# Sums over channels added on VectorE with one float32 matmul each, and the six-bank key round in one tile only

### Which function is being tuned?

```python
xn = _layernorm(x)                       # x: (8, 8192, 1024), LN over channels
return x + attn_ref(xn) + ffn_ref(xn)

def attn_ref(x):                         # RWKV-v4 block, E = 1024
    h = _ln(x)
    h1 = _time_shift(h)
    xk, xv, xr = (h * m + h1 * (1.0 - m) for m in (tm_mix_k, tm_mix_v, tm_mix_r))
    wkv = _wkv(xk @ tm_Wk, xv @ tm_Wv, -jnp.exp(time_decay), time_first)   # scan over time
    x = x + jax.nn.sigmoid(xr @ tm_Wr) * wkv @ Wo
    h = _ln(x)                           # the second normalization
    h1 = _time_shift(h)
    xk, xr = (h * m + h1 * (1.0 - m) for m in (cm_mix_k, cm_mix_r))
    kc = jnp.square(jax.nn.relu(xk @ cm_Wk))             # 1024 -> 4096, "key blocks"
    return x + jax.nn.sigmoid(xr @ cm_Wr) * (kc @ cm_Wv) # 4096 -> 1024, "value"

def ffn_ref(x):                          # ternary weights, 1024 -> 4096 -> 1024
    h = jax.nn.gelu(x @ _ternary(W1).T + b1, approximate=False)
    return h @ _ternary(W2).T + b2
```

### What was edited?

Three places change. The sums of the second norm in steady tiles leave their place between wo and w2 and become the beginning of the lane that applies the norm, in `ln2_hidden`, given out among the w2 blocks: VectorE adds the eight bfloat16 chunks, two at a time, into a float32 row of 2 x 512, folds its halves, and one float32 matmul with ones sums over the partitions. The sum of squares of the first norm is done in the same way for tiles j > 4. And the round that computes the first six key blocks side by side in six banks, part by part as the mixed chunks come ready, is left to tile 0; tiles 1 to 3 compute key blocks one after the other, each after the whole mix.

```diff
+    def chunk_sums(total, parts, ready, *free):
+
+        tok = DVE(lambda v: v.tensor_add(total, parts[0], parts[1]), ready, *free)
+        yield 1220.0
+        for part in parts[2:]:
+            tok = DVE(lambda v, part=part: v.tensor_add(total, total, part), tok, ready)
+            yield 1220.0
+        tk["summed"] = DVE(lambda v: v.tensor_add(total[:, 0:NT], total[:, 0:NT], total[:, NT:2 * NT]), tok)
+        yield 750.0
+
+    def sum_partitions(total):
+
+        bk = short_bank()
+        tok = PE(lambda t: t.matmul(pb[bk][:], ones_f[:], total[:, 0:NT], start=True, stop=True),
+                 [tk["summed"], *bank_free[bk]])
+        ln.pos += 900.0
+        return bk, tok
@@ ln0_stats
-        bk2 = short_bank()
         sqv = sq[:].rearrange("q a n -> q (a n)")
-        for c in range(EC):
-            t6 = PE(lambda t, c=c: t.matmul(pb[bk2][:], ones_bf[:], ck(sqv, c), start=c == 0, stop=c == EC - 1),
-                    [s, *bank_free[bk2]] if c == 0 else (), inc=c == EC - 1)
-        ln.pos += BLOCK_NS
+        if j > LAG:
+            yield from chunk_sums(TT[:, 2, :], [sqv[:, p * 1024:(p + 1) * 1024] for p in range(4)], s, tk.get("mixed"))
+            yield -2500.0
+            bk2, t6 = sum_partitions(TT[:, 2, :])
+        else:
+            bk2 = short_bank()
+            for c in range(EC):
+                t6 = PE(lambda t, c=c: t.matmul(pb[bk2][:], ones_bf[:], ck(sqv, c), start=c == 0, stop=c == EC - 1),
+                        [s, *bank_free[bk2]] if c == 0 else (), inc=c == EC - 1)
+            ln.pos += BLOCK_NS
@@ after ln2_stats
+    def ln2_hidden(t, ev, s):
+
+        yield -2500.0
+        for i, (src, ready) in enumerate(((xn[t % 2], ev), (xk2, s))):
+            yield from chunk_sums(TT[:, i, :], [src[:, p * 1024:(p + 1) * 1024] for p in range(4)], ready,
+                                  *tt_free, tk.get("mixed"), tk.get("sq_free"))
+            if i == 0:
+                yield -2500.0
+                bk1, s1 = sum_partitions(TT[:, 0, :])
+        yield -2500.0
+        bk2, s2 = sum_partitions(TT[:, 1, :])
+        yield from ln2_apply(t, s1, s2, bk1, bk2)
@@ tiles 0 to 3
-        gates = channel_stage(t, range(EC if t == LAG - 1 else EC - LATE), first, every, hooks, True)
+        gates = channel_stage(t, range(EC if t == LAG - 1 else EC - LATE), first, every, hooks, t == 0)
@@ steady tiles
-        lane2 = ln2_stats(t, ev, s)
+        lane2 = ln.start(0, ln2_hidden(t, ev, s))
```

### Where does the old version spend its time?

The page is one execution under the profiler, slowest core; times in us unless marked ns, Lnnn a source line. Parts: engine busy times, 40 slices in busy tenths (PEclk is TensorE's granted clock), DMA queues, the critical chain, the costliest instruction groups (busy, mean ns, idle before and its releaser), DMA issues.

```text
span 5052.5 us, 63792 instructions; the slowest of 8 cores (5035.6 to 5052.5 us)
## 1 busy us (share of the span) xinstructions
PE 4804.2 (95%) x21922; PEld 2154.2 (43%) x21922; DVE 2593.8 (51%) x3424; ACT 2133.8 (42%) x3436; POOL 430.0 (9%) x807
## 2 busy tenths in 40 slices
PE   4598988899999999999999999999999999999999
PEld 1233433344444444444444444444444444444444
DVE  7766667665555555455555545545564554230111
ACT  2444765663425444343544434354443434342111
POOL 0001111121010000001000000100001000000111
PEclk9899999999999999999999999999999999999999
DMA  7579788997474565647455564645657465566775
GB/s 170 141 181 264 240 258 253 280 307 242 168 230 165 187 201 174 224 159 230 158 191 197 173 227 167 218 165 196 198 169 228 168 192 183 170 188 195 228 224 179
DMA packets 273339, 1021.40 MB, mean 202 GB/s; under 512 B 34432, under 2 KB 34560, under 8 KB 267008
## 3 DMA queue, kind: packets, MB, share of 16 engines
q1 hardware_dynamic: 194112, 706.83, 42.3%
q0 software_dynamic: 78768, 310.43, 21.1%
q10 hardware_dynamic: 144, 0.07, 0.0%
HBM read 916.52 MB, written 127.93 MB: 207 GB/s over the span
## 4 chain that ended last, share of the span: by engine, by line
PE 89%; DMA 4%; DVE 3%; issue 2%; ACT 2%; POOL 0%; DVEq 0%; SPq 0%; ACTq 0%; POOLq 0%
PE pb L334 85%; PE pb L348 1%; DMA rb<-w2t 1%; PE pb L804 1%; PE pb L398 1%; PE pb L808 1%; DVE xr L434 0%; DMA ra<-wkvr 0%; DVE TT L429 0%; DMA ra<-zwkvr 0%; DVE xn L785 0%; DMA rb<-cwk 0%; DMA rb<-zcwk 0%; DMA rb<-cwv 0%; ACT RC L838 0%
## 5 line engine op out<-in xcount | busy, mean ns | idle before, releaser
L334 PE MATMUL pb<-big,rb 128*128 128x512 bf16 x8192 | 1798.8, 379 | 5.3 <-DMA rb<-cwv 3.5
L334 PE MATMUL pb<-xk,rb 128*128 128x512 bf16 x8000 | 1752.5, 380 | 35.1 <-ACT RC L838 32.2
L334 PEld LDWEIGHTS pb<-big,rb 128*128 128x128 bf16 x8192 | 801.6, 98 | 974.8 <-issue 11.0
L334 PEld LDWEIGHTS pb<-xk,rb 128*128 128x128 bf16 x8000 | 783.9, 98 | 989.3 <-issue 54.4
L838 ACT ACTIVATE RC<-pb 128x512 f32<-128x512 f32 x512 | 301.6, 589 | 715.3 <-PE pb L334 665.7
L721 ACT ACTIVATE big<-pb,vecs_s 128x512 bf16<-128x512 f32 x512 | 346.8, 686 | 568.7 <-PE pb L334 568.5
L753 DVE SCALAR_TENSOR_TENSOR RO<-pb,vecs_s,RO 128x512 f32<-128x512 f32 x128 | 95.9, 749 | 582.5 <-PE pb L334 395.1
L334 PE MATMUL pb<-xk,ra 128*128 128x512 bf16 x1024 | 255.2, 394 | 92.4 <-DVE xr L434 63.4
L840 ACT ACTIVATE big<-RC 128x512 bf16<-128x512 f32 x512 | 322.5, 630 | 47.0
L543 DVE TENSOR_TENSOR_SCAN W<-wdec,carry,pb 128x512 f32<-128x512 f32 x128 | 163.6, 1278 | 329.6 <-PE pb L334 329.6
L880 DVE TENSOR_TENSOR RO<-pb,RC 128x512 f32<-128x512 f32 x113 | 78.0, 690 | 476.7 <-PE pb L334 476.7
(11 more groups left out here) (104 smaller groups left out, 3991.5 us busy)
## 6 DMA issues: line engine op xcount, KB each, us to landing
rb<-zw1t SPq DMA_DIRECT2D x256, 512.0 KB, 3.9
rb<-zw2t SPq DMA_DIRECT2D x256, 512.0 KB, 5.5
rb<-zcwk SPq DMA_DIRECT2D x240, 512.0 KB, 4.7
rb<-zcwv SPq DMA_DIRECT2D x240, 512.0 KB, 6.4
ra<-zwkvr SPq DMA_DIRECT2D x120, 768.0 KB, 7.2
resS<-RO POOLq DMA_DIRECT2D x128, 256.0 KB, 5.9
rb<-w1t POOLq DMA_DIRECT2D x64, 512.0 KB, 8.1
rb<-w2t POOLq DMA_DIRECT2D x64, 512.0 KB, 9.3
```

What stands on the lines that cost most here:

```text
L334: tok = PE(lambda t, k=k: t.matmul(pb[bank][:], slot[:, col + k * 128:col + (k + 1) * 128], rhs[k], start=start and k == 0, stop=stop and ...
```

### How long did it take before?

| quantity | before |
|---|---|
| time, median of 3 runs | 5076.27 us (5054.06 to 5753.14) |
| profiled execution's own time; its span | 5054.1 us; 5052.5 us |
| TensorE (PE) matmul busy | 4804.2 us, 95% |
| VectorE (DVE) busy | 2593.8 us, 51% |
| ScalarE (ACT) busy | 2133.8 us, 42% |
| chain that ended last, by engine | PE 89%, DMA 4%, DVE 3%, issue 2%, ACT 2% |
| granted TensorE clock, by core | 0.977 to 0.984 |

### What did the forecast say?

TensorE was taken as the bound, busy 95% of the span: about 50 us out of steady tiles, 10 us back for waits, 5 us from tiles 1 to 3, so about 45 us off some 5060: 5015 us, range 4980 to 5055.

### Did it help?

Run time went down by 0.69%.

| quantity | before | after |
|---|---|---|
| time, undisturbed executions | 5054.1 to 5076.3 us | 5023.7 to 5032.4 us |
| ratio to before, 95% interval | | 0.9931 (0.9912 to 0.995) |
| profiled execution; its span | 5054.1 us; 5052.5 us | 5032.4 us; 5030.4 us |
| mean of the eight cores' spans, profiled | 5045.0 us | 5011.2 us |
| PE / DVE / ACT busy (slowest core) | 4804.2 / 2593.8 / 2133.8 us | 4777.6 / 2743.9 / 2136.2 us |

The change saves 0.7%. The forecast was 5015 us, 0.9% under its own base of 5060 us. The median over all executions (5295.5 us after) is not used, since many of them, before and after alike, were disturbed by a lowered clock on one die or both; ratios are of undisturbed runs.

A forecast was written before the change was run, and what follows sets the result against it.

The forecast's parts named there:

- What a steady tile loses and gains: Steady tiles: second norm's TensorE work and wait out, two float32 matmuls in, 3.2 us a tile; first norm 1.1 us.
- 0.5 us for a new wait: Steady tiles: allowance in case the last mix ends after the last value block, 0.5 us a tile.
- 0.6 us each: Second norm's two float32 matmuls in a steady tile: TensorE time for each, from recorded 633 ns against 394 ns.
- shrinks to about nothing: Steady tiles: 21 us between last mix and key blocks vanish; mix 10 to 15 us later, value blocks 4.4 us earlier.
- just about: Steady tiles: if the mix ends after the last value block, the receptance group's 5.2 us barely hides it.
- 5 us were set aside: Last tile, without a receptance group to hide the mix: 5 us of TensorE waiting allowed.
- The strongest way to slower: Normalization left behind the last value block: TensorE waits 7 us or more per steady tile, 84 against 50 us; 5095 us.
- The shorter round: 5 us: Tiles 1 to 3 lose the six-bank round and a 6.4 us ScalarE wait, mostly spent waiting at the next group; 5 us gained.
- the forecast 45 us: Whole kernel: total saving claimed, about 45 us off some 5060 us.

### Why was the prediction right, and which of its terms were off?

The main cause of the measured 0.7% is TensorE time taken out of the steady tiles, 3.71 us in each (297.22 to 293.51 us). With the sums changed and the six-bank round left as it was, the kernel took 0.9935 of the time before, against 0.9931 with both. The mechanism and the range were right; that the forecast for a steady tile came as near as it did is in part luck, since two errors offset each other.

- **What a steady tile loses and gains.** The forecast was 3.2 us for the second norm and 1.1 us for the first, less 0.5 us for a new wait: 3.8 us. Out go 24 bfloat16 matmuls at 0.216 us, 5.18 us, and the wait for the last eviction. That wait was priced by its row at 0.94 us and is worth 1.10 us: the idle time in the trace begins at the modelled end of the matmul before, 0.379 us after its start, and in a stream the next would have started 0.216 us after it. In come three float32 matmuls at 0.859 us, 2.58 us. 5.18 + 1.10 - 2.58 = 3.70 us.
- **The mis-sized term: "0.6 us each" for a float32 matmul.** It is 0.859 us. The row of the kernel before with a mean of 633 ns for float32 sums was read as one matmul; it counts 32 records for 16 matmuls, two records each, and each holds the engine for 0.429 us. With eight bfloat16 matmuls put back for each of the two hidden sums a late tile took 295.25 us, 1.74 us more, which is 2 x (8 x 0.216 - 0.859). The Trainium skill, FP8 and Floating Point Precision, section TensorE Precision Notes, says that true float32 takes four passes through the array; the trace agrees, with 0.859 us against 0.216 us for a bfloat16 matmul of the same 512 columns.
- **The margin: "shrinks to about nothing", with the receptance group's 5.2 us "just about" hiding the rest.** That group is the last three blocks (key, value, receptance) of the next tile, between the value blocks of the ffn and the first key block. Right: the mix ends 4.5 us after the last value block and 0.66 us before the first key block, and no steady tile but the last waits for it. One term was too small: the mix was to end 10 to 15 us later, and counted from the start of the output projection it ends 17.9 us later, while the key blocks come 2.8 us earlier. The 0.5 us a tile set aside for a wait was not needed, and by luck it offset most of the error on the float32 matmul. In the last tile, which has no such group, 5 us were set aside; the wait is 4.6 us, and eight matmuls at half pace behind it cost 1.7 us more.
- **The strongest way to slower.** It was a real one, and near. With the subtraction of the mean done twice, 4.9 us more of VectorE work in a tile, TensorE waited 3.6 us in every steady tile but the last and 8.8 us in that, and the kernel took 5094.4 us against 5055.3 us before, one execution each: the gain was lost and more. With 2.4 us more work in the sums ahead of it nothing changed (293.5 us a tile): VectorE stands idle for 5.55 us between the sums and the part that applies the norm, and of this pause 0.23 us were left, since the sums then ended 4.4 us later and the next eviction came 0.9 us earlier. With the subtractions doubled the pause kept its 5.55 us. So it is the place that decides: work ahead of the pause is hidden while it fits there, and work behind it meets the first key block.
- **The shorter round: 5 us.** About right in size: leaving the six-bank round to tile 0 took 7.1 us off the mean of the cores' spans when it was the only change, and 2.3 us when the sums were changed already; each is one execution against one, without an interval. The place was only partly right. It was said that the group behind the key blocks would wait longer; in tile 3 it does (4.65 us, from 2.10), but most is given back earlier, where the first key block now waits for the whole mix rather than its first quarter, 12.43 us in that tile. Waits of 28.5 us on ScalarE and on weights became 28.6 us on the mix (one core of each kernel); by the means of all cores 5 us were kept.
- **Not foreseen: the first steady tile is slower by 5.1 us** instead of faster by 3.8. The sums used to stand between the output projection and the value blocks of the ffn, and the first ternary value weights (zw2t) landed behind them. Without them TensorE waits 5.9 us for these weights (the first row below; it was 0.4 us in all before; on the eight cores the wait is 3.8 to 5.9 us), and 8 to 14 matmuls behind that wait run at half pace, 1.7 to 2.9 us more. The kernel with hidden bfloat16 sums has the same wait, 5.3 us, and the one with the sums in their old place and only the shorter round has at most 0.5 us. The traces show what holds the transfer back: on every core, before and after alike, its issue comes 0.55 us after the start of the last matmul of the output projection, and the first value block follows that matmul by 4.8 to 6.2 us before and by 4.2 to 6.3 us after. So, counted from that matmul, the weights land no later than before; the sums and their wait used to fill that time. Some 2 us more stand in longer waits for the weights of the output projection itself, for which no cause was tried.

Who PE waited for from tile 4 on, after (releaser: us in total, times, longest), with the waits of the first and of the last steady tile:

```profile
PE pb L334 <- DMA rb<-zw2t: 5.9, 1, 5.9
PE pb L334 <- DVE xr L457: 4.6, 1, 4.6
```

The output projection's last blocks, the issue of the first value weights and the first value block in the first steady tile, before and then after (PE, SP and PE: start us, us, instruction, idle before; SP issues the transfers):

```profile
1140.45 10.52 PE L334 MATMUL pb<-att,rb 128*128 128x512 bf16 x48 [2.91 <-DMA rb<-zwo]
1151.15 22.91 SPq L233 DMA_DIRECT2D rb<-zw2t  x12
1155.69 3.61 PE L334 MATMUL pb<-big,rb 128*128 128x512 bf16 x16 [0.17 <-DMA rb<-zw2t]
```

```profile
1151.39 7.07 PE L334 MATMUL pb<-att,rb 128*128 128x512 bf16 x32 [0.54 <-DMA rb<-zwo]
1158.64 15.00 SPq L233 DMA_DIRECT2D rb<-zw2t  x9
1164.35 13.96 PE L334 MATMUL pb<-big,rb 128*128 128x512 bf16 x56 [5.89 <-DMA rb<-zw2t]
```

In sum, per core: 36.2 us from ten tiles and 6.3 us from the early ones, less 5.1 us in the first steady tile and 3.7 us behind the output projection of the last: 33.8 us of 5045.0 us. Of the 11 us by which this falls short of the forecast 45 us, the first steady tile alone makes 8.9 us.

### What carries over to other kernels?

Where TensorE is the bound and VectorE has time, adding chunks on VectorE first and summing over partitions with one matmul pays by (matmuls left out x their spacing) less the float32 matmul, which here cost as much as four bfloat16 ones; count records against the matmuls that the program issues before a mean is taken for the cost of one. Work moved off the bounding engine lengthens another chain: read how far that chain's end then is from its first user in every kind of tile, the first and the last above all, and remember that a barrier taken out may have been what a transfer landed behind.

### What did the runs show of the hardware?

The price of a wait of TensorE is not its length alone. With the subtraction done twice, the same gap of 3.96 us between two matmuls came in each steady tile but the last, and it was followed by about 6, 8 or 14 matmuls at 0.427 us in place of 0.216 us, mostly in turn from tile to tile: 1.3, 1.7 or 2.9 us on top. Where it was 8, five matmuls at full pace came first. So late tiles took 298.6, 298.9 or 300.2 us though the wait was always the same; two of them on one core had no slow matmul behind the wait and took 297.25 us. The Trainium skill, TensorE: Matmul & The Clock Gate, section Why this matters for your kernels, says that idle gaps between bursts of matmuls bring the half clock back; the granted clock of 0.55 behind such a wait agrees, though in those two tiles the same gap did not do so. The gap of about 1.3 us between the starts of two matmuls that the kernel before had in each steady tile brought no slower matmuls.
